# Dummy products ahead of the first transposes: 14 in place of 29, and the score constant moved behind the scores into another PSUM bank

**Trace summary.** One profiled execution on the slowest core, in us unless ns is written; L12 is line 12 of the kernel. 1 busy time (PEld: TensorE's weight loads), 2 busy tenths in 40 slices (PEclk: granted clock), 3 DMA queues, 4 the chain that ended last, 5 costly groups with the idle time before them and its releaser, 6 DMA issues. The chain is left out here.

```text
span 154.2 us, 3308 instructions; the slowest of 8 cores (153.4 to 154.2 us)
## 1 busy us (share of the span) xinstructions
PE 146.8 (95%) x924; PEld 131.8 (85%) x924; DVE 111.2 (72%) x433; ACT 97.4 (63%) x232; POOL 57.7 (37%) x119
## 2 busy tenths in 40 slices
PE   7999999999999999999999999999999998987991
PEld 7999888888899888888999888888998897987891
DVE  1604864899476368655679978558799899999993
ACT  3306797579793595528764588763896499168920
POOL 3400030163421703946426310190596260625420
PEclk9999999999999999999999999999999999999999
DMA  3899996000000000000000000000000001001263
GB/s 109 180 209 258 293 220 203 4 0 0 4 0 0 4 0 4 0 0 0 2 4 0 2 0 0 4 0 0 0 2 4 0 4 68 4 0 64 74 204 136
DMA packets 6253, 7.94 MB, mean 52 GB/s; under 512 B 726, under 2 KB 4188, under 8 KB 6236
## 3 DMA queue, kind: packets, MB, share of 16 engines
q1 hardware_dynamic: 6092, 7.62, 18.1%
q10 hardware_dynamic: 144, 0.13, 0.2%
HBM read 5.65 MB, written 2.10 MB: 50 GB/s over the span
## 5 line engine op out<-in xcount | busy, mean ns | idle before, releaser
L391 POOL TENSOR_TENSOR rstd<-var_eps,minus_half 128x2 f32<-128x2 f32 (+1 forms) x34 | 23.9, 709 | 64.3 <-DVE var_eps L642 64.2
L463 ACT ACTIVATE h_of<-xs,shift,rstd 128x256 f32<-128x256 f32 x48 | 26.0, 601 | 12.3 <-DVE shift L647 11.9
L631 DVE BATCH_NORM_STATS2 stats<-xs 128x6 f32<-128x256 f32 x64 | 23.4, 412 | 3.6 <-DMA xs<-in_x 3.5
L812 PE MATMUL banks<-wts_hi,agg_hi 128*128 128x256 f32 x64 | 19.0, 297 | 0.6 <-DVE agg_lo L702 0.6
L812 PE MATMUL banks<-wts_hi,agg_lo 128*128 128x256 f32 x64 | 18.0, 281 | 0.0
L812 PE MATMUL banks<-wts_lo,agg_hi 128*128 128x256 f32 x64 | 18.0, 281 | 0.0
L678 DVE SCALAR_TENSOR_TENSOR xs<-banks,xs 128x512 f32<-128x512 f32 x16 | 11.0, 687 | 7.1 <-PE banks L950 4.4
L812 PE MATMUL banks<-wts_hi,h2t_hi 128*128 128x512 f32 x32 | 13.1, 411 | 0.0
L655 DVE TENSOR_TENSOR h0t_lo<-banks,h0t_hi 128x512 fp32r<-128x512 f32 (+1 forms) x9 | 5.6, 630 | 10.3 <-ACT h0t_hi L496 7.4
L812 PEld LDWEIGHTS banks<-wts_hi,agg_hi 128*128 128x128 f32 x64 | 12.1, 189 | 0.9 <-issue 0.8
L812 PE MATMUL banks<-wts_hi,h2t_lo 128*128 128x512 f32 x32 | 12.6, 394 | 0.0
(11 more groups left out here) (113 smaller groups left out, 388.8 us busy)
## 6 DMA issues: line engine op xcount, KB each, us to landing
xs<-in_x SPq DMA_DIRECT2D x7, 256.0 KB, 8.2
wts<-in_w SPq DMA_DIRECT2D x7, 256.0 KB, 6.0
out<-xs SPq DMA_DIRECT2D x7, 256.0 KB, 2.4
adj_sb<-in_adj SPq DMA_DIRECT2D x8, 128.0 KB, 7.7
xs<-in_x SPq DMA_DIRECT2D x2, 128.0 KB, 2.3
wv_t_sb<-in_wv_t SPq DMA_DIRECT2D x1, 256.0 KB, 5.2
w_att_t_sb<-in_w_att_t SPq DMA_DIRECT2D x1, 256.0 KB, 6.1
gcn_bias_row<-in_b_gcn SPq DMA_DIRECT2D x1, 128.0 KB, 7.6
```

The costliest lines, as they stand in the source:

```text
L391: pool.tensor_tensor(rstd[:, s, p, lo:hi], var_eps[:, s, p, lo:hi], minus_half[:, 0:hi - lo], ALU.pow)\
L463: last = act.activation(h_of[s][:, p % RING, b, :], xs[:, p, b, :], ACT.Relu, bias=shift[:, s, p, b:b + 1], scale=scale[:, p, b:b + 1])
L631: last = dve.bn_stats(stats[:, s, p, b, :], xs[:, p, b, :])
L812: last = pe.matmul(dst, left[:, c, b, :], right(c), start=(first and c == 0 and i == 0), stop=(closes and c == chunks - 1 and i == 2), ski ...
```

**Starting point.**

- time, median of 3 runs: 155.66 us (155.58 to 155.75)
- the profiled execution: 155.91 us, span 154.2 us on the slowest core (153.4 to 154.2)
- TensorE (PE) busy: 146.8 us (95%), 924 matmul passes
- VectorE (DVE) busy: 111.2 us (72%)
- ScalarE (ACT) busy: 97.4 us (63%)
- GpSimd (POOL) busy: 57.7 us (37%)
- passes of dummy products (L772): 58, busy 11.5 us

**Computes.**

```python
h = relu(layernorm(x));  x = x + L0(h, adj, ...)   # attention diffusion, K = 3
h = relu(layernorm(x));  x = x + L1(h, adj, W)     # mean over neighbours, concatenated
h = relu(layernorm(x));  x = x + L2(h, adj, ...)   # symmetric GCN with bias
h = relu(layernorm(x));  x = x + L3(h, adj, w, a)  # tanh-limited attention

# the part of L0 that the change touches
Xw = X @ Wv + bv
sj = Xw @ aw[:d, 0]
si = Xw @ aw[d:, 0]
e  = leaky_relu(sj[:, None, :] + si[:, :, None] + ab[0], 0.2)
# the kernel makes u = Wv @ aw (step "score") and the constant of
# bv @ aw and ab (step "sconst"), so that the scores are h @ u + constant
```

**Change tried.** Three tables change. The score constant (`sconst`) is made behind the score vectors instead of at the head of TensorE's queue, and into bank 5 instead of bank 0. The dummy products are 14 instead of 29: 10 ahead of the transposes of graph 0 (19 before, 7 ahead of the constant and 12 behind it), 1 ahead of graph 1, 2 ahead of the score vectors, 1 ahead of pair 1. The tables of the other engines stay as they are.

```diff
 PE_ORDER = {
-    "sconst": [0],
+    "sconst": [3.5],
     "turn0": [(1, 2), 4, 12, 14, 27, 29, 58, 62],
     "score": [3],
     "w2": [5, 6, 19, 20, 36, 37, 69, 70],
...
 BANK = {
     "score": [0],
-    "sconst": [0],
+    "sconst": [5],
...
-WARM_UPS = {('sconst', 0): 7, ('turn0', 0): 12, ('turn0', 1): 4, ('score', 0): 4, ('turn0', 2): 2}
+WARM_UPS = {('turn0', 0): 10, ('turn0', 1): 1, ('score', 0): 2, ('turn0', 2): 1}
 WARM_BANK = 7
```

**Outcome.** The kernel now needs 2.5% more time.

The changed kernel takes 159.53 us (159.30 to 159.80) against 155.63 us before: a ratio of 1.0250, interval 1.0232 to 1.0268, so 3.9 us slower. The forecast of 153.6 us was wrong in its direction.

The account below looks back on a forecast made before the run. TensorE was taken to bound the kernel, held at the head by its dummies. 8.3 + 1.7 + 1.3 + 1.2 = 12.5 against 14.60 gave 2.1 us earlier, so 155.66 - 2.1 = 153.6 us, range 152.6 to 156.2.

Parts of the forecast that it names:

- TensorE's head sets the end: TensorE's queue head: its own dummy products hold it, and what starts earlier there should end earlier, by 2.1 us.
- the forecast time of the first real product: On TensorE, behind scores, constant and normalisation of pair 1: 12.5 us against 14.60 before.
- the scores start at 8.3 us: On TensorE, the scores wait for their weights, issued at 3.1 us and landed 5.2 later, at 8.3.
- the dummy time that the forecast counted as removable: At TensorE's head: dummies ran to 10.6 us; ten would end near 5.5, the transposes and three more by about 8.
- 1.7 us for what stood there before: On TensorE, from the start of the scores to the first real product: 1.72 us before the change.
- 1.3 for the constant: Behind the scores, the constant now comes in series: 1.29 us, from its row at 4.18 to 5.47.
- 1.2 for the normalisation of pair 1: Normalisation of pair 1 in series, its shift behind the constant on VectorE: two times 0.60 us.
- The forecast's rival: Clock not up at the first real products: head about 1 us more, products 2.5 more, 156.9 us; slower chance 0.26.

**Why the prediction was wrong.**

**What held.** That TensorE's head sets the end was right: on all eight cores of every kernel that was traced, the span is the start of `w10` (TensorE's step behind the first real products, `w2`) plus 135.9 to 136.3 us (before: 17.99 and 154.2 us; changed kernel: 22.05 and 158.0 on the slowest core, 16.50 and 152.6 on the quickest; with the dummies cut and the constant left at the head: 13.36 and 149.4 on the quickest). For cores whose loads land early the forecast time of the first real product came out: 12.5 us, measured 12.56 on the quickest core of the changed kernel. That was partly luck, as its terms missed both ways: on that core the constant took 0.83 us and not 1.3, the wait for the normalisation of pair 1 took 1.62 and not 1.2, and the transposes behind it 0.74, at the lower clock, and not 0.39. And `w2`, which the forecast left as it was, took 3.94 us there in place of 3.39.

**The step that failed first: one core's landing time stood for all eight.** The forecast let the scores start at 8.3 us, when their weights had landed on the core that was slowest before. After the change the slowest core was another one, core 4, and its scores started at 12.15, 3.85 us later; that is the larger part of the 6.2 us by which `w10` missed the forecast there (22.05 against 12.5 and 3.4 for `w2`). On that core the load of pair 1 landed at 9.3 us and the scores' weights 7.5 us after their issue in place of 5.2; and since VectorE takes the statistics of pair 1 ahead of graph 1's shift, the graph 1 transposes waited for that load. The kernel before had the same spread (VectorE could start on pair 1 at 5.1 to 9.0 us by core, the weights landed 5.1 to 7.3 us after issue), with all spans of its profiled execution within 0.8 us: its dummies ran to about 10 us on every core and hid it. So most of the dummy time that the forecast counted as removable was, on the late cores, waiting that had to be passed in any case. Only 0.58 us of it came free there: the scores of that core started at 12.73 before.

**The second: part of the chain was priced at the higher clock.** From the start of the scores to the first real product the forecast added 1.7 us for what stood there before, 1.3 for the constant and 1.2 for the normalisation of pair 1: 4.2. On the slowest core it took 5.36 us (12.15 to 17.51), and the 24 products of `w2` took 4.54 us to the start of `w10` in place of 3.41. The scores took 1.57 us in place of the 0.81 inside that 1.7, and the transposes of pair 1 0.74 in place of 0.38. The row of the scores that gave 1.7 stood behind 5 us of dummies, at 2.4 GHz; the constant's 1.3 came from a row at the lower level and held (1.43). In the changed kernel the clock had risen under the ten dummies on that core, fell to the 1.2 GHz level in the pauses after them, and rose again only in the course of `w2`, at about 21 us. This is how the Trainium skill has it ("TensorE: Matmul & The Clock Gate", section "What's actually happening": "the default state is throttled, and activity releases the throttle"); the trace agrees with 0.50 for the granted clock from 8 to 20 us on that core, and 1.00 from 22 us on.

**The slower case was named, and too small.** The forecast's rival, a clock that isn't up at the first real products, was given 156.9 us and a chance of 0.26. Its condition came about on all eight cores of the profiled execution, where `w2` took 3.9 to 5.2 us in place of 3.4. It lacked the late loads, and they came with a lower clock already under the scores: on the four cores where VectorE could start on pair 1 only at 6.9 to 9.3 us, the stretch from the scores to the transposes of pair 1 took 4.6 us; on the four where it started at 5.3 to 5.4, it took 3.3. That the wait for pair 1's load is the pause in which the clock falls isn't shown: with VectorE's statistics of pair 1 put behind the shift of graph 1, so that the graph 1 transposes don't wait for that load, the stretch still took 4.0 to 4.8 us on seven of the eight cores.

**The main cause of the 3.9 us.** Late loads left the slowest core a gain of only 0.58 us, and against it stood two costs: the constant and the normalisation of pair 1 in series behind the scores, and a lower clock from the scores into `w2`. Each part of the change alone is slower: with the constant behind the scores and all 29 dummies kept the kernel took 157.80 us (ratio 1.0109, 1.0050 to 1.0168); with the constant at the head and 14 dummies, 156.78 (1.0064, 1.0039 to 1.0090); with both, 159.53 (1.0250, 1.0232 to 1.0268). On the slowest core of the changed kernel (core 4), before and after, `w10` starts 4.19 us later (17.86, 22.05), and its terms are these:

| | us |
|---|---|
| scores start earlier (12.73, 12.15) | -0.58 |
| constant and normalisation of pair 1 in series behind the scores, at 2.4 GHz (the run with TensorE kept busy: 3.30 in place of 1.34 from scores to the transposes of pair 1) | +1.96 |
| the rest of that stretch, through the lower clock (4.62 in place of 3.30) | +1.32 |
| transposes of pair 1 at the lower clock (0.74 in place of 0.38) | +0.36 |
| `w2` partly at the lower clock (4.54 in place of 3.41) | +1.13 |

The clock makes up 2.81 of these. With the constant moved and TensorE kept busy by dummies up to the first real product, `w2` took 3.4 us on every core and the kernel 157.76 us in place of 159.53. That run also shows that the moved constant costs with the clock up (ratio 1.0107 to 1.0187 against the kernel before). The order's 1.96 us is read from its rows, the same on all eight cores, and not from its time: 157.76 is 2.0 us above the kernel before, but in its profiled execution `w10` starts only 1.03 us later on the slowest core, as the scores start 0.91 us earlier, so the likeness of 1.96 and 2.0 shows nothing.

Of the 1.96 us the wait is 1.12 and the constant's own time 0.84: with TensorE kept busy and VectorE reading the constant later, so that the normalisation of pair 1 doesn't wait for it, the stretch took 2.18 us in place of 3.30. The time of that run (157.25 us) doesn't confirm the split, as its executions lasted some 1.3 us longer beyond their slowest span than those of the other kernels, and no trace shows where. With VectorE reading the constant later in the changed kernel itself, it took 158.21 us: part of the loss can be had back that way.

The two parts together cost more than their sum (2.50% against 1.73%), but the three intervals nearly cover the difference. What the traces show of it: with all 29 dummies but the constant behind the scores, the clock was still up for the scores and the constant, and fell behind them on seven of eight cores; with the dummies cut too, it was down for the scores already on the late cores. The other PSUM bank went with the moved constant in every run; TensorE never waits ahead of the constant in the rows shown, so no price of the bank shows there.

**What to carry to other kernels.**

Dummy products that fill the time until loads land cost little on the cores where the loads are late (0.58 us here), and the time is that of the slowest core: before such work is counted as removable, read the landing times on every core, not on the one that was slowest while they were hidden. A price read from a row behind warm-up work holds only at that clock; for a plan that leaves pauses, price the thin steps and the first real products at the lower level too. And before a step is moved back in one engine's queue, look at who waits for it in another's: what is queued behind that wait (here the shift of pair 1) moves back with it.

**What was not expected of the hardware.**

The same loads, issued at the same place of the queue, landed some 4 us apart on the eight cores of one execution: before the change VectorE's statistics of pair 1 started at 5.1 to 9.0 us, and from 8.1 us on it was this load that they had waited for. Which cores were late changed from run to run (1, 3, 4 and 6 before the change, 0, 3, 4 and 6 after it). And the granted clock in the rows can miss a low stretch: on core 6 of the changed kernel it reads 1.00 throughout,

```profile
18.00:20.00 2.00, 2.00 (x11) 1.00 0.96 200
```

with 11 products in 2 us as on core 4, where it reads 0.50; the products' own spacing, 0.215 us in place of 0.12, tells the level there. The dummies of the kernel before, at 0.22 us a pass under a clock of 1.00, are the same case.
